# Four row-indexed writes in flight: groups of four, or each behind its own fourth-last

### What is the reference?

```python
x = L0_attn_x                                   # 8 x 512 x 128, float32
xn = layernorm(x)
s = attention(xn)                               # 2 query heads, 1 key and value head, rotary, causal
probs = softmax(xn @ router.T)                  # 8 experts
top, idx = top_k(probs, 2)                      # each token goes to 2 experts
g = silu(sum over its experts of
         gate * ((gelu(xn @ wg[e].T + bg[e]) * (xn @ w1[e].T + b1[e])) @ w2[e].T + b2[e]))
x = x + s * g
xn = layernorm(x)
s = recurrent_block(xn)                         # convolution, gated state, memory, gated FFN
x = x + s * silu(tanh(xn @ W @ A1 @ A2 + bias))
```

### What was edited?

Before, the first write of a group waits for the landing of three writes of the group before, and the last write of a group waits for the landing of that group's fourth. After, each write waits on its own semaphore alone, that is, for the landing of the write four places before it. The first four writes wait for nothing in both. Nothing else changes.

```diff
                 for i in range(SCAT_BURST):
                     n = group * SCAT_BURST + i
-                    if burst and i == 0:
-                        for j in range(SCAT_BURST - 1):
-                            pool.wait_ge(scat[j], 16 * burst)
-                    if burst and i == SCAT_BURST - 1:
+                    if burst:
                         pool.wait_ge(scat[i], 16 * burst)
                     pool.indirect_dma_start(
```

### Where does the old version spend its time?

One profiled execution on the slowest core, in us unless ns is written; L12 is line 12 of the kernel. 1 busy time (PEld: TensorE's weight loads), 2 busy tenths in 40 slices (PEclk: granted clock), 3 DMA queues, 4 the chain that ended last, 5 costly groups with the idle time before them and its releaser, 6 DMA issues.

```text
span 534.1 us, 12322 instructions
## 1 busy us (share of the span) xinstructions
PE 511.3 (96%) x3148; PEld 385.9 (72%) x3149; DVE 384.7 (72%) x1110; ACT 312.0 (58%) x828; POOL 242.7 (45%) x251
## 2 busy tenths in 40 slices
PE   9998999699969999999999999999999999999997
PEld 4765676466647799999999999989955545545544
DVE  6767976468838456776677887968777888788664
ACT  5544464254545766666666676858586576657521
POOL 4522666656563013333335664654645557624310
PEclk9999999799999999999999999999999999999999
DMA  8910033223542445556568765647410000000001
GB/s 257 396 62 1 21 94 102 84 85 115 155 134 46 12 108 143 130 148 147 143 164 222 194 152 135 177 115 183 115 56 20 0 21 20 20 1 21 21 0 39
DMA packets 85284, 54.19 MB, mean 101 GB/s; under 512 B 53088, under 2 KB 70016, under 8 KB 85104
## 3 DMA queue, kind: packets, MB, share of 16 engines
q1 hardware_dynamic: 80912, 44.66, 32.4%
q0 software_dynamic: 4320, 8.92, 4.7%
HBM read 37.82 MB, written 15.74 MB: 100 GB/s over the span
## 4 chain that ended last, share of the span: by engine, by line
PE 84%; DVE 8%; issue 4%; ACT 2%; another core or an unknown queue 2%; DVEq 1%; ACTq 0%; POOL 0%; POOLq 0%
PE bank L996 12%; PE bank L1014 11%; PE bank L1005 11%; PE bank L1127 5%; PE bank L1133 5%; PE bank L918 5%; PE bank L1159 4%; PE bank L878 4%; PE bank L859 3%; PE bank L866 3%; PE bank L894 2%; PE bank L810 2%; PE bank L1066 1%; DVE AR L1456 1%
## 5 line engine op out<-in xcount | busy, mean ns | idle before, releaser
L696 POOL DMA_INDIRECT rows_y<-YO,W1E x71 | 73.3, 1033 | 117.6 <-DVE YO L1530 114.0
L2031 ACT ACTIVATE AR<-bank,BGT 128x128 f32<-128x128 f32 x284 | 81.0, 368 | 67.5 <-PE bank L996 65.6
L1547 DVE SCALAR_TENSOR_TENSOR AR<-bank,B1T,AR 128x128 f32<-128x128 f32 x284 | 79.8, 343 | 13.3 <-ACT AR L2031 7.6
L660 POOL DMA_INDIRECT slots_x<-XR,SLOT x64 | 63.8, 997 | 40.2 <-issue 22.7
L996 PE MATMUL bank<-AR,WGE 128*128 128x128 f32 x568 | 76.1, 277 | 1.5 <-DVE AR L1505 0.9
L1014 PE MATMUL bank<-W2E,AR 128*128 x568 | 75.1, 275 | 0.3 <-DVE AR L1547 0.3
L1005 PE MATMUL bank<-AR,WGE 128*128 128x128 f32 x568 | 75.0, 275 | 0.0
L996 PEld LDWEIGHTS bank<-AR,WGE 128*128 128x128 f32 x568 | 69.3, 192 | 5.2 <-issue 4.1
L1934 ACT ACTIVATE AR<-bank,AR 128x512 f32<-128x512 f32 (+1 forms) x64 | 33.8, 528 | 63.2 <-DVE AR L1456 50.3
L1014 PEld LDWEIGHTS bank<-W2E,AR 128*128 128x128 f32 x568 | 69.1, 192 | 0.5 <-issue 0.5
L1005 PEld LDWEIGHTS bank<-AR,WGE 128*128 128x128 f32 x568 | 69.1, 192 | 0.0
(11 more groups left out here) (220 smaller groups left out, 907.7 us busy)
## 6 DMA issues: line engine op xcount, KB each, us to landing
WGE<-in_wgu SPq DMA_DIRECT2D x71, 256.0 KB
XG<-slots_x SPq DMA_DIRECT2D x140, 32.0 KB
slots_x<-W1E SPq DMA_DIRECT2D x7, 585.0 KB, 8.4
X<-in_x SPq DMA_DIRECT2D x8, 256.0 KB, 6.6
SPARE<-in_wgu SPq DMA_DIRECT2D x8, 256.0 KB
W2E<-in_w SPq DMA_DIRECT2D x8, 256.0 KB
XR<-rows_y SPq DMA_DIRECT2D x8, 256.0 KB, 2.9
XNT<-rows_y SPq DMA_DIRECT2D x8, 256.0 KB, 3.2
```

The lines of the kernel that those rows point to most:

```text
L660: pool.indirect_dma_start(out=slots_x, out_offset=bass.IndirectOffsetOnAxis(ap=SLOT[:, k, n:n + 1], axis=0), in_=XR[:, n, :], in_offset=No ...
L696: pool.indirect_dma_start(out=rows_y, out_offset=bass.IndirectOffsetOnAxis(ap=DST[:, j:j + 1], axis=0), in_=YO[q % 2][:], in_offset=None). ...
L1547: s = dve.scalar_tensor_tensor(out=HT[u][:, c, :], in0=B[3 + u][:, c * P:(c + 1) * P], scalar=B1T[:, bass.ds(e, 1), c], in1=ZB[u][:, c, :] ...
L2031: act.activation(ZB[u][:, c, :], B[1 + u][:, c * P:(c + 1) * P], ACT.Gelu, bias=BGT[:, bass.ds(e, 1), c]).then_inc(c_gelu, 1)
```

### How fast was the old version?

| | before |
|---|---|
| median of 3 runs | 559.98 us (545.66 to 563.47) |
| the profiled execution's own time | 535.97 us |
| its span | 534.1 us |
| TensorE (PE) busy | 511.3 us, 96% |
| VectorE (DVE) busy | 384.7 us, 72% |
| ScalarE (ACT) busy | 312.0 us, 58% |
| GpSimd (POOL) busy | 242.7 us, 45% |
| the 64 writes of L660 (busy, idle before) | 63.8 us, 40.2 us |
| chain that ended last, PE's share | 84% |

### What was predicted before the run?

The prediction took the kernel to be bound by TensorE, with the writes holding nobody up in attention. Its terms summed to 0 us on the path, with second-order shifts of a few us, giving 557 us, range 541 to 567 us.

### What happened to the run time?

The kernel now needs 8.9% more time.

| | before | after |
|---|---|---|
| median | 548.37 us (10 runs, 537.70 to 563.63) | 589.61 us (10 runs, 588.34 to 590.64) |
| ratio, 95% interval | | 1.089 (1.084 to 1.094) |
| the profiled execution's own time, span | 535.97, 534.1 us | 589.97, 587.9 us |
| PE busy | 511.3 us | 514.7 us |
| the writes: first start to last end | 59.9 to 167.3 us | 59.2 to 145.8 us |

What follows compares the result with a forecast made beforehand.

Steps and rivals of the forecast that it cites:

- The writes go out faster: GpSimd's 64 writes beside attention: 81 us possible instead of 107 us; end estimated 8 to 18 us earlier, near 155 us.
- the six long waits: At six group heads GpSimd waited for a landing, 16.5 us in all; part of that was to go.
- even where nothing was outstanding: A write at a group's head has 0.86 us before it, against 0.30 us inside; 15 heads save up to 0.55 us each.
- The stage is bound by TensorE, and the table has 15 us to spare: Beside attention PE is 96% busy; the table is ready some 15 us before the first gate step, so more slack buys nothing.
- The sum on the path is 0 us: Over attention and the start of the experts, the faster writes change the path by 0 us.
- Denser writes shift such collisions, by a few us either way: In attention, TensorE lost 3.3 us while weights and rows moved together; denser writes shift such losses by a few us.
- The stall of 3.3 us at 155 us: One place in attention where TensorE lost 3.3 us while weights and rows were both moved; the clock fell in one slice there.
- The way to the slow side: In attention, three or four more 3.3 us stalls with lower clock: some 15 us more, about 573 us; over 2% slower: 0.12.
- The range of 541 to 567 us: Whole kernel: forecast range around 557 us; chance of staying within 2% 0.74.

### Why was the prediction wrong?

The main cause of the 9%: without the wait for the landing of the group before, GpSimd sent a row-indexed write every 1.32 us instead of every 1.65 us in the mean, and at that rate the semaphore increments of TensorE, its signals that a result is ready, reached the other engines up to 42 us late. Attention, which passes from TensorE to VectorE and ScalarE and back several times for each block of queries, all but stopped: TensorE was busy for 6.2 us of the 40 us from 100 to 140 us. That the dense stream is the cause is shown. With a fill of 120 columns put ahead of every write and no wait for a landing put back, the writes were 1.56 us apart, and the kernel took 521.2 us instead of 589.6 us.

- **The writes go out faster: right, but by more than was said.** The prediction had their end move from 167 to near 155 us, 8 to 18 us earlier; they ended at 145.8 us, 21.5 us earlier, since all of the six long waits went and not a part of them. Part of the reasoning was wrong: the 0.86 us at a group's head was taken for the cost of the waits "even where nothing was outstanding". It was a wait for a landing that the profile had put down to "issue". With three waits that are always met put there, the head took 0.30 us. So in the kernel before the stream was held back at the other heads too, and not only at the six.
- **The stage is bound by TensorE, and the table has 15 us to spare: right, and not enough.** In the kernel before, TensorE began the first gate step of the experts 17 us after SyncE had begun to fetch the table; only where a long pause kept the writes 1.71 us apart did it wait for the table, 7.0 us. But slack at the end of the writes doesn't say what they do to the engines while they run.
- **"The sum on the path is 0 us": this step failed.** The prediction put the change at nothing on the path, because it counted only what waits for the writes. It left out that the writes can slow an engine that never waits for them. The path grew by 53.8 us, all of it ahead of the first gate step.
- **"Denser writes shift such collisions, by a few us either way": wrong in size and in cause.** The stall of 3.3 us at 155 us and others like it in the kernel before were the sign of it. Their rows said "issue" and named no load; they were put down to weights and rows that moved together. There was more of it than one place: TensorE was busy for 8.5 us of the 13.35 us from 93.5 to 106.8 us, and for 8.2 us of those from 146.9 to 160.2 us. The granted clock, which the prediction had fall at the stall, was full there (1.00), and fell to 0.71 in the first of the two slices. Transposes that ended at 152.01 us were copied out only from 159.14 us, 7.1 us later. From 80 to 145 us the kernel after the change issued two weight loads instead of 16 and stalled far more. The way to the slow side that the prediction named, three or four more such stalls and 573 us, had the direction right; the stall isn't added once per collision but holds for as long as the stream lasts.
- **The range of 541 to 567 us** leans on the spread of the runs of the kernel before. Much of that spread fits the same cause: the landing waits left the writes 1.44 us apart from 82.8 to 110.2 us, where small changes of the rate cost much. The kernels with paced writes at 1.56 and 1.71 us had medians of 521 to 529 us, under every run of the kernel before that was measured beside them. That the spread itself comes from it is argued, not shown.

The wait for the landings was a governor that nobody had to have meant as one: it stretched the gap at every group's head, and up to 4.2 us when landings were slow. "Each waits for its fourth-last" looks like the same limit of four in flight; at 1.3 us a write, with the last one landed within 1.7 us of its end, it never binds. Nor does a limit of three, with which the kernel took 589.7 us.

What stays open is where TensorE's increments queue. The trace shows that they keep their order, that those of VectorE and ScalarE show no such delay, and that the last six came within 0.23 us of each other, about 4 us after the last landing. The number in flight was not varied apart from the rate: the limits of four and three didn't bind, and a tighter one was not tried. Whether the number of rows or the bytes of a write count was not tried.

### What carries over to other kernels?

Before taking a wait away from a stream of row-indexed DMA writes, look at what the other engines do while it runs, not only at who waits for it; a wait can be what keeps the stream slow enough. If several engines stand still together and the trace gives their waits to "remote" or an unknown queue in a kernel of one core, compare the end of TensorE's instruction with the start of the one that waits for it. Then pace the stream by a fixed piece of work and look for the rate that is slow enough for the engines and still fast enough for the reader: here one write of 128 rows of 520 bytes in 1.56 us was the best, at 1.47 us the time was 553.3 us, and at 1.71 us the reader began to wait.

### What did the hardware show that was not expected?

- TensorE's increments came up to 42 us late while one indirect write of 128 rows went out every 1.3 us (36 to 44 us at the longest in the other three runs at that rate). After the stream they were recorded within 0.02 us of the matmul's end. Those of VectorE were recorded within 0.02 us during the stream as well.
- The step is steep: 589.6 us at one write in 1.32 us, 553.3 us at 1.47 us, 521.2 us at 1.56 us.
- A semaphore wait that is already met ahead of an indirect write on GpSimd cost nothing: 0.30 us from write to write with three more waits as without.
- The DMA engines gave no sign: they were 18% busy from 100 to 140 us, where TensorE stood still most.
